# A transformer block on one core: weight maxima per load portion, bias blocks on GpSimd, and moved row statistics

## What was changed

The two loads of query and key weights get a semaphore each, and VectorE reduces each portion as it lands and then combines the two results. The blocks that spread the bias and scale rows (`fbo`, `diag`) are made by GpSimd, between its two fills of `kz`, and no longer by VectorE. ScalarE normalises batch 0 before it copies the spread rows out of the bank. VectorE makes the first low part of batch 0 between the transposed maxima and the scale, and the second behind the scale. The row sums of batch 7 are split: the means stay where they were, and the squares go behind the first half's exponentials in ring -1. The inverse roots of batches 1 to 7 and the product `bvs` go into the second gap of ring 0; the normal rows of batch 1 are all made at the end of ring 0; the row maximum of batch 1 and the four parts of the output weights' maximum move to later gaps. TensorE gets 40 filler products in ring -1, and all fillers write another bank.

```diff
--- before.py
+++ after.py
@@ -88,6 +88,7 @@
         amax = sb("amax", [P, NB], f32)
         wmax = sb("wmax", [P, NG], f32)
         omax = sb("omax", [P, 4], f32)
+        wqk_max = sb("wqk_max", [P, KT, 2], f32)
         wall = sb("wall", [P, NG], f32)
         sc = sb("sc", [P, NG], f32)
         inv = sb("inv", [P, NG], f32)
@@ -216,7 +217,8 @@
 
 
         x_loaded = [sem(f"x_loaded{b}") for b in range(NB)]
-        wqk_loaded = sem("wqk_loaded")
+        wqk_loaded = [sem(f"wqk_loaded{k}") for k in range(KT)]
+        fbo_set = sem("fbo_set")
         wv_loaded = sem("wv_loaded")
         wo_loaded = sem("wo_loaded")
         wr_loaded = sem("wr_loaded")
@@ -442,7 +444,7 @@
             sp.dma_start(vec[:], vec_d).then_inc(vec_loaded, 16)
             for k in range(KT):
                 half = slice(k * C_V // KT, (k + 1) * C_V // KT)
-                sp.dma_start(wst_qk[:, half], weights_d[:, half]).then_inc(wqk_loaded, 16)
+                sp.dma_start(wst_qk[:, half], weights_d[:, half]).then_inc(wqk_loaded[k], 16)
             sp.dma_start(tabraw[:], tab_d).then_inc(tab_loaded, 16)
             b4 = bqk_d.rearrange("(q p c e r) -> r q p c e", q=NQ, p=2, c=4, e=2)
             for h in range(4):
@@ -569,8 +571,16 @@
             pool.affine_select(out=maskb[:], in_=maskb[:], compare_op=ALU.is_ge, fill=MASKED, base=0,
                                pattern=[[-1, P]], channel_multiplier=1).then_inc(consts, 1)
 
-            for par in range(2):
-                pool.memset(kz[par], 0.0).then_inc(kz_zero, 1)
+            pool.memset(kz[0], 0.0).then_inc(kz_zero, 1)
+            pool.wait_ge(consts, 6)
+            pool.wait_ge(vec_loaded, 16)
+            pool.tensor_tensor(fbo[:], vec[:, V_BO:V_BO + KT], vec[:, V_FB:V_FB + KT], ALU.add).then_inc(fbo_set, 1)
+            pool.wait_ge(fbo_set, 1)
+            for k in range(KT):
+                pool.tensor_scalar(diag[:, k], ident[:], fbo[:, k:k + 1], 1.0, ALU.mult, ALU.mult)
+                last = pool.tensor_scalar(diag[:, KT + k], ident[:], vec[:, V_FS + k:V_FS + k + 1], 1.0, ALU.mult, ALU.mult)
+            last.then_inc(diag_done, 1)
+            pool.memset(kz[1], 0.0).then_inc(kz_zero, 1)
 
             pool.wait_ge(setup_done, 1)
             pool.wait_ge(tab_loaded, 16)
@@ -745,6 +755,11 @@
 
             def row_sums(b):
 
+                row_means(b)
+                row_squares(b)
+
+            def row_means(b):
+
                 tiles, base = range(b * NT, b * NT + NT), (2 * NT + 2) * (b - 3)
                 all_tiles = slice(b * NT, b * NT + NT)
                 act.wait_ge(x_loaded[b], 16)
@@ -752,6 +767,11 @@
                     act.activation(xn1[1][:, t % NT, :], x_sb[:, t, :], ACT.Identity, accum_out=nw3[:, 1, t:t + 1]).then_inc(act_step, 1)
                 act.wait_ge(act_step, base + NT)
                 act.activation(nbx[:, all_tiles], nw3[:, 1, all_tiles], ACT.Copy, scale=-1.0 / D).then_inc(act_step, 1)
+
+            def row_squares(b):
+
+                tiles, base = range(b * NT, b * NT + NT), (2 * NT + 2) * (b - 3)
+                all_tiles = slice(b * NT, b * NT + NT)
                 act.wait_ge(act_step, base + NT + 1)
                 for t in tiles:
                     act.activation(xn1[1][:, t % NT, :], x_sb[:, t, :], ACT.Square, bias=nbx[:, t:t + 1],
@@ -764,10 +784,10 @@
 
                 act.activation(wgroup(wh, g), staged(g), ACT.Copy, scale=inv[:, g:g + 1]).then_inc(done, 1)
 
+            normal_rows(0, range(NT))
             act.wait_ge(rows_mm, 1)
             act.activation(fbow[:], ob[:, 0:D], ACT.Copy)
             act.activation(wsxw[:], ob[:, D:2 * D], ACT.Copy).then_inc(fb_done, 1)
-            normal_rows(0, range(NT))
             for k in range(KT):
                 columns_high(0, k)
             act.wait_ge(setup_done, 1)
@@ -797,7 +817,7 @@
                 elif -AHEAD < n < 3 - AHEAD:
                     row_sums(n + AHEAD + 4)
                 elif n == 3 - AHEAD:
-                    row_sums(7)
+                    row_means(7)
                     act.wait_ge(c_loaded, 16 * 3)
                     act.activation(w8[:], w8st.rearrange("p (k c w) -> p k c w", k=KT, w=2)[:, :, :, 0], ACT.Copy).then_inc(w8_done, 1)
                     act.wait_ge(setup_done, 2)
@@ -879,20 +899,22 @@
                 high_o(n + AHEAD - 1)
                 pt_whole(n, 1)
                 exps(n + 1, 0, e, (3,))
-                if 0 <= n < NB - 1:
+                if n == -1:
+                    row_squares(7)
+                if 1 <= n < NB - 1:
                     normal_rows(n + 1, (0,))
                 pt_whole(n, 2)
                 exps(n + 1, 1, e, (1,))
                 if 1 <= n < NB:
                     columns_high(n, 1)
-                if 0 <= n < NB - 1:
+                if 1 <= n < NB - 1:
                     normal_rows(n + 1, (1,))
                 exps(n + 1, 1, e, (0, 2))
                 pt_whole(n, 3)
                 exps(n + 1, 1, e, (3,))
                 later_weights(n)
                 if 0 <= n < NB - 1:
-                    normal_rows(n + 1, (2, 3))
+                    normal_rows(n + 1, (2, 3) if n else range(NT))
 
             for n in range(-AHEAD, NR + 1):
                 ring(n)
@@ -1173,26 +1195,20 @@
                                                             in1=high[:, :, head], op0=ALU.mult, op1=ALU.subtract)
                 last.then_inc(qk_lo, 1)
 
-            def bias_rows():
-
-                dve.wait_ge(consts, 6)
-                dve.wait_ge(vec_loaded, 16)
-                link(dset, dve.tensor_tensor(fbo[:], vec[:, V_BO:V_BO + KT], vec[:, V_FB:V_FB + KT], ALU.add))
-                for k in range(KT):
-                    dve.tensor_scalar(diag[:, k], ident[:], fbo[:, k:k + 1], None, ALU.mult)
-                    last = dve.tensor_scalar(diag[:, KT + k], ident[:], vec[:, V_FS + k:V_FS + k + 1], None, ALU.mult)
-                last.then_inc(diag_done, 1)
-
             dve.memset(ones[:], 1.0).then_inc(ones_set, 1)
-            bias_rows()
             row_sums(0)
             inverse_roots(slice(0, 1), 0)
-            dve.wait_ge(wqk_loaded, 32)
-            weight_maximum(slice(G_Q, G_V))
             for k in range(KT):
-                columns_low(0, k)
+                dve.wait_ge(wqk_loaded[k], 16)
+                for g in (G_Q, G_K):
+                    half = staged(g)[:, k * 8:(k + 1) * 8]
+                    last = dve.tensor_reduce(wqk_max[:, k, g - G_Q:g - G_Q + 1], half, AX.XYZ, ALU.max, apply_absolute_value=True)
+            link(dset, last)
+            dve.tensor_tensor(wmax[:, G_Q:G_V], wqk_max[:, 0], wqk_max[:, 1], ALU.max).then_inc(wmax_done, 2)
             over_partitions(2, 0)
+            columns_low(0, 0)
             weight_scale(slice(G_Q, G_V), 0)
+            columns_low(0, 1)
             dve.wait_ge(b_loaded, 16 * 16)
             for g in (G_Q, G_K):
                 dve.tensor_scalar(bcol[:, :, g - G_Q], bcol[:, :, g - G_Q], inv[:, g:g + 1], None, ALU.mult)
@@ -1215,7 +1231,6 @@
                     row_sums(2)
                 elif n == 3 - AHEAD:
                     weight_scale(slice(G_V, G_O), 1)
-                    dve.tensor_scalar(bvs[:], vec[:, V_BV:V_BV + NP], inv[:, G_V:G_V + 1], None, ALU.mult)
 
             def low_part(c):
 
@@ -1232,7 +1247,7 @@
 
             def first_gap(n):
 
-                if 0 <= n < NB:
+                if 0 <= n < NB and n != 1:
                     row_maximum(n)
                 if n == NB - 1:
                     dve.wait_ge(amax_done, NB)
@@ -1253,10 +1268,15 @@
                 if n == -1:
                     weights_low(G_V, (wv_hi, 1), wv_lo)
                 elif n == 0:
-                    part_maximum(0)
-                    part_maximum(1)
-                elif n == 1 or n == 2:
-                    part_maximum(n + 1)
+                    dve.wait_ge(act_stats, NB - 3)
+                    inverse_roots(slice(1, NB), 1)
+                    dve.tensor_scalar(bvs[:], vec[:, V_BV:V_BV + NP], inv[:, G_V:G_V + 1], None, ALU.mult)
+                elif 1 <= n <= 3:
+                    if n == 1:
+                        row_maximum(1)
+                    part_maximum(n - 1)
+                    if n == 3:
+                        part_maximum(3)
                 elif n == 5:
                     column_maximum(slice(G_O, G_L), 2)
                     weight_scale(slice(G_O, G_L), 2)
@@ -1290,10 +1310,7 @@
 
             def ring_end(n):
 
-                if n == -1:
-                    dve.wait_ge(act_stats, NB - 3)
-                    inverse_roots(slice(1, NB), 1)
-                elif n == 7:
+                if n == 7:
                     quantise(0, 0)
                 elif n == 8:
                     input_scale()
@@ -1600,7 +1617,7 @@
             def fill(count):
 
                 for _ in range(count):
-                    pe.matmul(sx[:, 0:P], identb[:], maskb[:], start=True, stop=True)
```

(3 more changed lines are left out.)

## What the kernel has to compute

```python
x  = L0_attn_x                                   # (8, 512, 256) float32
xn = layernorm(x)
x  = x + attention(xn) + int8_linear(xn)         # 16 heads of 64, rotary, causal softmax
xn = layernorm(x)                                # int8_linear quantises with one maximum of |xn| over all of x
x  = x + gated_softmax(xn) @ xn + receptance_key_value(xn)
```

## Where the time went without the edit

| what | value |
|---|---|
| median of 3 executions | 1072.95 us (1070.72 to 1073.18) |
| the profiled execution's own time | 1072.73 us |
| its span | 1070.6 us |
| PE, DVE, ACT, POOL busy | 1017.5, 838.8, 742.4, 765.6 us |
| mean granted clock of TensorE | 0.994 |

### One profiled run, no edit

One profiled execution on the slowest core, in us unless ns is written; L12 is line 12 of the kernel. 1 busy time (PEld: TensorE's weight loads), 2 busy tenths in 40 slices (PEclk: granted clock), 3 DMA queues, 4 the chain that ended last, 5 costly groups with the idle time before them and its releaser, 6 DMA issues.

```text
span 1070.6 us, 24096 instructions
## 1 busy us (share of the span) xinstructions
PE 1017.5 (95%) x8446; PEld 704.2 (66%) x8446; DVE 838.8 (78%) x1762; ACT 742.4 (69%) x2014; POOL 765.6 (72%) x936
## 2 busy tenths in 40 slices
PE   4779999999999999999999999999999978989998
PEld 3446665666666666666666666666666755767676
DVE  6988889878778888877777777777777746878885
ACT  4958887656666666666666666666666766979994
POOL 3666767768777777878787778677877545868884
PEclk9989999999999999999999999999999999999999
DMA  8633434333332333233324323433333100000011
GB/s 274 209 89 110 140 128 136 90 124 94 115 112 90 110 113 94 89 109 90 94 90 119 94 90 95 119 93 90 89 90 94 47 1 1 21 21 21 21 40 41
DMA packets 99703, 98.73 MB, mean 92 GB/s; under 512 B 13312, under 2 KB 95360, under 8 KB 98944
## 3 DMA queue, kind: packets, MB, share of 16 engines
q1 hardware_dynamic: 99584, 97.19, 29.8%
HBM read 56.25 MB, written 40.90 MB: 91 GB/s over the span
## 4 chain that ended last, share of the span: by engine, by line
PE 74%; DVE 13%; ACT 6%; issue 3%; POOL 2%; DMA 1%; SPq 0%; ACTq 0%; DVEq 0%; POOLq 0%
PE bank L1620 23%; PE bank L1704 12%; PE bank L1718 12%; PE bank L1735 8%; PE bank L1691 6%; PE bank L1692 5%; PE bank L1693 2%; PE bank L1908 2%; PE bank L1854 2%; ACT arena L848 1%; DVE nm L1344 1%; DVE arena L1497 1%; DMA arena<-in_weights 1%; DVE arena L1359 1%; POOL arena L617 1%
## 5 line engine op out<-in xcount | busy, mean ns | idle before, releaser
L617 POOL TENSOR_SCALAR arena<-arena,rc 128x128 f32<-128x128 f32 (+3 forms) x512 | 275.7, 559 | 204.5 <-DVE rc L1352 202.2
L848 ACT ACTIVATE arena<-bank,nm 128x256 f32<-128x256 f32 (+3 forms) x512 | 268.4, 527 | 81.3 <-DVE nm L1344 69.7
L1344 DVE TENSOR_REDUCE nm<-bank 128x1 f32<-128x256 f32 (+3 forms) x512 | 230.4, 480 | 89.9 <-PE bank L1693 86.7
L1704 PE MATMUL bank<-ident,arena 128*128 128x128 f32 x1280 | 217.5, 278 | 12.8 <-DVE arena L1359 6.5
L1704 PEld LDWEIGHTS bank<-ident,arena 128*128 128x128 f32 x1280 | 144.9, 141 | 50.1 <-DVE arena L1359 23.6
L856 ACT ACTIVATE arena<-bank 128x512 f32<-128x512 f32 (+3 forms) x256 | 111.5, 435 | 78.8 <-PE bank L1704 78.5
L1692 PE MATMUL bank<-arena 128*128 128x256 f16 (+3 forms) x512 | 153.7, 300 | 0.0
L1691 PE MATMUL bank<-arena 128*128 128x256 f16 (+3 forms) x512 | 147.8, 301 | 5.1 <-ACT arena L848 3.4
L1718 PE MATMUL bank<-arena 128*64 128x512 f32 (+3 forms) x1024 | 152.0, 439 | 0.0
L1359 DVE COPY arena<-bank 128x512 f32<-128x512 f32 (+3 forms) x256 | 124.0, 484 | 22.3 <-PE bank L1704 18.1
L1718 PEld LDWEIGHTS bank<-arena 128*64 128x64 f32 x1024 | 67.8, 136 | 94.3 <-issue 73.6
(11 more groups left out here) (171 smaller groups left out, 2288.5 us busy)
## 6 DMA issues: line engine op xcount, KB each, us to landing
arena<-scr SPq DMA_DIRECT2D x320, 128.0 KB, 2.7
scr<-arena SPq DMA_DIRECT2D x256, 128.0 KB
arena<-in_weights SPq DMA_DIRECT2D x5, 1024.0 KB, 7.4
x_sb<-in_x SPq DMA_DIRECT2D x8, 512.0 KB, 8.5
out<-x_sb SPq DMA_DIRECT2D x16, 256.0 KB, 2.2
xscr<-arena SPq DMA_DIRECT2D x12, 256.0 KB, 3.1
xsh<-xscr SPq DMA_DIRECT2D x6, 256.0 KB, 3.5
xsl<-xscr SPq DMA_DIRECT2D x6, 256.0 KB, 3.7
```

The costliest lines, as they stand in the source:

```text
L617: last = pool.tensor_scalar(pr[slot][:, OFF[i]:OFF[i + 1]], pr[slot][:, OFF[i]:OFF[i + 1]], rc[:, slot, i:i + 1], 1.0, ALU.mult, ALU.mult)
L848: act.activation(pr[slot][:, OFF[i]:OFF[i + 1]], s_tile[i], ACT.Exp, bias=nm[:, slot, i:i + 1], accum_out=sm[:, slot, i:i + 1]).then_inc(e ...
L1344: dve.tensor_reduce(nm[:, slot, i:i + 1], s_tile[i], AX.X, ALU.max, negate=True).then_inc(max_done, 1)
L1704: last = pe.transpose(banks[5 + h][:, (i - j) * P:(i - j + 1) * P], pr[2 * par + h][:, OFF[i] + j * P:OFF[i] + (j + 1) * P], ident[:])
```

## A guess before measuring

No single engine bounds the kernel: a VectorE, ScalarE and DMA chain feeds TensorE up to about 66 us, TensorE is busy from 80 us. 2.4 + 1.2 + 5.8 - 1.3 - 1.5 + 0.5 = 7.1 us off 1072.95: 1065.9 us, range 1061.5 to 1069.8.

## Timing with the edit

The kernel needs nearly the same time, 0.19% less.

| | before | changed |
|---|---|---|
| median, 20 executions each | 1072.99 us (1070.72 to 1076.08) | 1071.3 us (1067.62 to 1073.0) |
| ratio to before | | 0.9981 (95% interval 0.9972 to 0.9989) |
| span of the traced execution | 1070.6 us | 1065.5 us |
| mean granted clock of TensorE in it | 0.994 | 0.998 |

The change is worth 0.2%, about 1.7 us, where 7.1 us were forecast. The traced execution of the changed kernel is the shortest of its 20 and has the highest granted clock of them; the one of the kernel before lies in the middle of its own. The 5.1 us between the two traces are therefore not what the change brings, and much of what follows is about that difference.

The account below looks back on a forecast made before the run.

Parts of the forecast that it names:

- The start: Before the query and key scale: half the reductions fit before the second weight load, one low part fills a wait; 2.4 us off.
- The squares of batch 7: ScalarE before the first exponentials: squares leave, about 2.4 us, and about 1.2 us returns behind waiting exponentials; 1.2 us net.
- The roots out of the chain ahead of pair 0: Inverse roots from 60.13 to 65.99 us, while ScalarE is idle 7.42 us, leave the chain: 5.8 us off.
- What returns inside pair 0: Pair 0: TensorE's values and transposes become visible, about 1.3 us, and the returning roots cost about 1.5 us.
- The term for the roots: Pair 0: 12 steps of 0.2 us less two maxima moved out, about 1.5 us, more if GpSimd stretches them.
- What returns later: Pairs 1 to 3: no term in the sum; stretching by moved work was named only as a danger.
- the shifted maxima stretch pairs 0 to 3: Danger: with roots and batched normal rows, they stretch these pairs by 8 us or more, ending near 1074 us; slower 0.03.
- The clock: TensorE at 66 to 70 us: less idle time and 40 fillers spare about 0.5 us of the granted clock of 0.76.

## Review

### Why the prediction was wrong

The forecast was 1065.9 us (1061.5 to 1069.8) with a sum of 7.1 us gained; 1071.3 us were measured, 1.7 us gained (ratio 0.9981, interval 0.9972 to 0.9989), and in a second timing 1071.73 us beside 1072.07 us (ratio 0.9992, 0.9982 to 1.0002). The direction was right, the size not. The main cause: moving the inverse roots and the maxima from ahead of pair 0 into pairs 0 to 3 brought nothing, since VectorE is on the chain there too. The lead over the kernel before (how much earlier the same instruction starts in the changed kernel's trace) was 3.87 us at the end of ring -1, 9.72 us at the first maximum of pair 0, and 3.8 us again from pair 3 on. With the whole move undone the kernel took 1069.47 us beside 1071.96 us before (ratio 0.9973, 0.996 to 0.9986), no less a gain than with it. The rest of the shortfall goes with TensorE's clock: the execution of the changed kernel in which these leads are read had a mean granted clock of 0.998, and its other 30 executions had 0.991 to 0.995.

Step by step:

- **The start, forecast 2.4 us.** The step fell short: 1.43 us at the scale of the query weights. The statistics of batch 0 did start 1.5 us earlier, at 4.69 us. But the bias blocks now delay GpSimd's second fill of `kz`, 1.80 us long, to 6.65 us, and beside it a root step of VectorE took 2.02 us instead of 0.17. With that fill moved 13 us later the step took 0.26 us and the lead at the end of ring -1 rose from 3.87 to 5.50 us; that kernel took 1068.86 us beside 1072.07 us. The prediction counted what left VectorE and not what the move did on GpSimd. On the shared way to memory, the Trainium skill ("SBUF — State Buffer", section "SBUF: two separate sides") says that GpSimd and certain VectorE instructions take one pair of ports as an exclusive lock for a whole instruction; the trace agrees, with 2.02 us beside the fill and 0.26 us without it. The fill does not hold up every instruction: in its later place VectorE's low parts took 2.07 us beside it, as they did without it.
- **The squares of batch 7, forecast 1.2 us net** (2.4 us leave the stretch, 1.2 us return). The sum with the first step came out, 3.6 us forecast to the end of ring -1 and 3.87 us measured, but in part by luck: the start gave 1 us less, and this step 2.4 us instead of 1.2. The lead was 3.80 us at the first exponentials of ring -1 and did not fall behind them, so nothing of the 1.2 us is seen to return. The trace of before ran part of ring -1 (54.4 to about 57.9 us) at half clock and that of the changed kernel did not, which can hide it; the two are not separable in these traces. The 40 fillers are not shown to be the reason: without them the clock was at full speed there as well, and the median was the same within 0.3 us.
- **The roots out of the chain ahead of pair 0, forecast 5.8 us.** Right: 9.72 less 3.87, 5.85 us.
- **What returns inside pair 0, forecast 2.8 us** (1.3 for TensorE's uncovered work, 1.5 for the roots). 9.72 less 6.19 is 3.53 us. The term for the roots was too small. By its own figures it was twelve steps of 0.2 us less two part maxima of 1.27 us together, which is 1.1 us and not 1.5. The twelve steps and the bias took 4.6 us, two of them over 1 us each beside GpSimd, so that 3.35 us net came back for the roots alone, and little of the 1.3 us for TensorE. ScalarE waited 4.40 us and TensorE 3.83 us meanwhile: the idle time changed places, it did not go.
- **What returns later: not in the sum.** This step failed most plainly, and is the largest miss. The two part maxima that leave pair 0 were booked as a saving there and never charged where they went: the four parts went on to pairs 1 to 3, and pair 3 got two where it had none (1.27 us); the lead fell by 1.20 us there. The row maximum of batch 1 (1.21 us), for which the sum had no term, went from the first gap of pair 1, where VectorE waited anyway, to the second, where the chain passes, and the lead fell by 1.13 us. From pair 0 to pair 3 the lead fell by 2.35 us together. A kernel with the roots back and the maxima still moved had both steps and took as long as the kernel before (ratio 1.0, 0.999 to 1.0009); one with the maxima back too, and with them the normal rows of batch 1, had neither. That the steps are those of the maxima and not of the normal rows is read from the chain of waits, where the maxima stand with 1.13 and 1.19 us. The prediction had named this among the dangers, that "the shifted maxima stretch pairs 0 to 3", but gave it 8 us and little chance instead of a term in the sum.
- **The clock, forecast 0.5 us gained in pair 0.** That the change spares the clock there is not shown. Two executions of the changed kernel were traced, the shortest of 20 and the longest of 11, and TensorE had the same hole of 3.83 us in pair 0 in both. Behind one, TensorE ran on at 2.4 GHz; behind the other the clock was at half, 1.2 GHz, from about 68.9 to 72.4 us, and 1.65 us were lost. The kernel without the 40 fillers had the same hole and half clock behind it, and 2.41 us of lead at pair 4 beside 2.24 us. With 66 filler products in the hole the clock held, and the kernel took 1068.79 us beside 1071.96 us (ratio 0.9965, 0.9952 to 0.9979); its five executions had 0.996 or 0.997, above all but one of the 31. The Trainium skill ("TensorE: Matmul & The Clock Gate", section "HAM oscillation — how this bites in real kernels") says that a long enough gap between groups of matmuls makes the next group start at the lower clock. Without the 40 fillers the group behind the hole did start at half clock; in one trace of the changed kernel it started at full clock and fell to half about 0.9 us later, and in the other it did not fall at all.

3.87 + 5.85 - 3.53 - 2.35 gives the 3.8 us of lead that stay. Of these the move has 0 us, and less than that at an equal clock: the trace of before ran at half clock in pair 0 (six products in 2.24 us instead of 1.29), and VectorE's waits for TensorE there, 0.40 and 0.49 us, are what full speed could have saved it, so that the move stands at about -0.9 us by this estimate. In the first trace the lead grew by a further 1.3 us behind pair 63; in the second 1.6 us went in pair 0 and 2.9 us behind pair 63. The medians of two timings, 1.7 us and 0.3 us below the kernel before, lie between a gain of 5.1 us in the first trace and a loss of 0.6 us in the second. The clocks on record do not say that the change worsens the clock against the kernel before: the mean over 31 executions of the changed kernel is 0.9935, over 29 of the kernel before 0.9923. In which stretch each execution was at half clock can't be read, since only two were traced; that the phase behind pair 63 takes 204.0 to 208.2 us of the same code is shown, whether the change shifts its mean is open.

### What to carry to other kernels

When work is moved off a critical stretch, charge it where it lands, by asking there which engine's wait ends last: VectorE was busy 62.2 of 70 us in the pairs, and the two pieces put into a gap that the chain passes still cost 1.13 of 1.21 us and 1.20 of 1.27 us. A trace of one execution can be the luckiest of twenty, or the unluckiest of eleven: before reading a gain from a pair of traces, compare the traced times with the medians, and the granted clock of both. Where an idle hole of TensorE must stay ahead of busy stretches, try filling it with products that nobody needs: 66 of them in a hole of 3.83 us went with 0.35% instead of 0.1 to 0.2%, where the moving of the roots and maxima brought nothing. It does not always pay: 40 fillers before pair 0 changed the median by less than 0.3 us.

### What the hardware showed that was not expected

- A fill by GpSimd (128x2048 float16, 1.80 us) held up a VectorE instruction on four columns for 2.02 us; without it that took 0.26 us. The same fill beside VectorE's low parts of the weights (instructions on 128x256 elements) left their 2.07 us as they were.
- The same idle hole of TensorE (3.83 us) was followed by half clock in one execution and by full clock in another of the same program; the fall cost 1.65 us at once and showed as a step in the lead that stayed up to pair 63. In a third trace, of the kernel without the 40 fillers, the first product behind the hole already ran at half clock.
- The phase behind pair 63 has stretches at half clock in all eight traces, in different places: 204.0 us to 208.2 us for the same instructions.
